# Graph attention and a mixture of experts: a rearranged first stage, adds straight into the output, and a later first block

## The edit

1. First stage: statistics, transposes and projections run tile by tile together. The raw x is transposed, the mean is taken out of the weights (a product with a constant matrix), and the rows are scaled by the reciprocal root on the way out of PSUM. Before, all statistics came first.
2. The check of the spread of scores moves into the edge stage, behind the first eight gathers; the list indices are loaded in the first stage.
3. The blocks are added straight to the output; the accumulator and the copy at the end are gone. An add waits for the block two before it, and for the one just before it only where the group or the expert changes (always in the first group); a third column of the block table holds the value waited for.
4. `BLK0` is 37 instead of 31, the places of the parts are new, and scatter and block table have places of their own. The third group's activation (neg, pos) stands at the steps of the first blocks.

```diff
-BLK0 = 31
-AT = [dict(scale=0, bias=1, stats=2, stats_b=3, root=4, norm=5, gamma=6, beta=7, neg=8, pos=9, add=10, columns=11,
-           again=12, again_b=13, root2=14, second=15, first_expert=16, second_expert=17, shares=18, places=19),
-      dict(scale=5, bias=5, stats=15, stats_b=15, root=20, norm=20, gamma=21, beta=22, neg=23, pos=24, add=25, columns=26,
-           again=26, again_b=27, root2=28, second=29, first_expert=31, second_expert=32, shares=33, places=34),
-      dict(scale=20, bias=20, stats=29, stats_b=30, root=33, norm=33, gamma=34, beta=34, neg=35, pos=35, add=35, columns=38,
-           again=38, again_b=39, root2=39, second=40, first_expert=42, second_expert=43, shares=44, places=45)]
-for begin in (36, 50, 64, 78):
-    AT.append(dict(scale=begin, bias=begin + 1, stats=begin + 2, stats_b=begin + 3, root=begin + 4, norm=begin + 5, gamma=begin + 7,
-                   beta=begin + 8, neg=begin + 9, pos=begin + 10, add=begin + 10, columns=begin + 13, again=begin + 13, again_b=begin + 14,
-                   root2=begin + 15, second=begin + 16, first_expert=begin + 18, second_expert=begin + 19, shares=begin + 20,
-                   places=begin + 21))
+BLK0 = 37
+AT = [dict(scale=0, bias=1, stats=2, root=4, norm=5, gamma=6, beta=7, neg=8, pos=9, add=10, store=11, columns=11, again=12, root2=14,
+           second=15, first_expert=16, second_expert=17, shares=18, places=19, scatter=19, table=19),
+      dict(scale=5, bias=5, stats=15, root=20, norm=20, gamma=21, beta=22, neg=23, pos=24, add=25, store=26, columns=26, again=26,
+           root2=28, second=29, first_expert=30, second_expert=30, shares=31, places=31, scatter=31, table=40),
+      dict(scale=20, bias=20, stats=32, root=33, norm=33, gamma=35, beta=36, neg=37, pos=38, add=38, store=43, columns=43, again=43,
+           root2=44, second=45, first_expert=46, second_expert=47, shares=48, places=48, scatter=49, table=49)]
+for begin in (50, 64, 78, 92):
+    AT.append(dict(scale=begin - 10, bias=begin - 9, stats=begin - 8, root=begin - 6, norm=begin - 2, gamma=begin, beta=begin + 1,
+                   neg=begin + 2, pos=begin + 3, add=begin + 4, store=begin + 8, columns=begin + 7, again=begin + 7, root2=begin + 8,
+                   second=begin + 9, first_expert=begin + 10, second_expert=begin + 11, shares=begin + 12, places=begin + 12,
+                   scatter=begin + 13, table=begin + 13))
+AT[3].update(scale=34)
+THIRDS = ((0, 1, 2), (3, 4), (5, 6))
...
+                    def store_table(g):
+                        sp.wait_ge(h_out, CH * (g + 1))
+                        sp.dma_start(table_tiles[:, g * CH:(g + 1) * CH, :], hs[:, (g % 2) * CH:(g % 2 + 1) * CH, 0:ROW]).then_inc(table_out, 16)
+                        sp.wait_ge(table_out, 16 * (g + 1))
...
+                    def high(t):
                         act.wait_ge(xT_done, t + 1)
-                        nc.scalar.activation(xn[:, j, :], xs[:, bass.ds(t, 1), :], ACT.Identity,
-                                             bias=nmr[:, bass.ds(t, 1)], scale=rstd[:, bass.ds(t, 1)]).then_inc(xn_ready, 1)
-
+                        if t >= CH:
+                            act.wait_ge(h_done, t - CH + 1)
+                        nc.scalar.activation(xTh[:, t % CH, :], ps_T[:, t % TB, 0:D], ACT.Identity).then_inc(xh_ready, 1)
+
+                    def scale_rows(t):
+                        g, j = t // CH, t % CH
+                        act.wait_ge(h_done, t + 1)
+                        act.wait_ge(rstd_ready, 1 + sum(lo <= g for lo, _ in ROOT_CHUNKS[1:]))
+                        if j == 0 and g >= 2:
+                            act.wait_ge(table_out, 16 * (g - 1))
+                            act.wait_ge(a_out, g - 1)
+                        nc.scalar.activation(hs[:, (g % 2) * CH + j, :], ps_h[:, t % HB, 0:HR], ACT.Identity,
+                                             scale=rstd[:, t:t + 1]).then_inc(h_out, 1)
...
-                    chunk_pairs(dve, statistics)
-                    dve.wait_ge(wg_in, 16)
-                    nc.vector.tensor_reduce(wg_mean[:], wg_all[:].rearrange("p d e -> p e d"), AX.X, ALU.add)
-                    dve.drain()
-                    nc.vector.tensor_scalar(wg_mean[:], wg_mean[:], 1.0 / D, None, ALU.mult)
-                    inverse_root(nc, meanvar[:, :, 1], roots, root_i, rstd[:])
...
+                    for t in range(TILES):
+                        low(t)
+                        if t < len(STATS_AT):
+                            for k in range(STATS_AT[t]):
+                                tile_stats(CH + sum(STATS_AT[:t]) + k)
+                        if 1 <= t <= len(STATS_AT):
+                            dve.drain()
+                            for k in range(STATS_AT[t - 1]):
+                                tile_mean(CH + sum(STATS_AT[:t - 1]) + k)
+                        for k in range(1, 4):
+                            if 0 <= t - ROOT_AT[k] <= NEWTON:
+                                root(k, t - ROOT_AT[k])
...
+                    def transpose(t):
+                        if t % CH == 0:
+                            pe.wait_ge(x_in[t // CH], 16)
+                        if t >= TB:
+                            pe.wait_ge(xT_ready, t - TB + 1)
+                        for k in range(KD):
+                            i = nc.tensor.transpose(ps_T[:, t % TB, k * P:(k + 1) * P], xs[:, t, k * P:(k + 1) * P], ident[:])
+                        i.then_inc(xT_done, 1)
+
+                    def project(t):
+                        if t >= HB:
+                            pe.wait_ge(h_out, t - HB + 1)
+                        pe.wait_ge(xT_ready, t + 1)
+                        for k in range(KD):
+                            high, low = (part[:, t % CH, k * P:(k + 1) * P] for part in (xTh, xTl))
+                            for n, (a, w) in enumerate(((high, w_high), (high, w_low), (low, w_high))):
+                                i = nc.tensor.matmul(ps_h[:, t % HB, 0:HR], a, w[:, k, :], start=(k + n == 0), stop=(k == KD - 1 and n == 2))
+                        i.then_inc(h_done, 1)
+
+                    pe.wait_ge(mean_ready, 2)
+                    transpose(0)
+                    transpose(1)
+                    pe.wait_ge(wsum_ready, 1)
...
+                    for k in range(KD):
+                        i = nc.tensor.matmul(ps_h[:, 0, 0:HR], mean_of[:], w_aug[:, k, :], start=k == 0, stop=k == KD - 1)
+                    i.then_inc(mean_done, 1)
...
+                    for t in range(TILES):
+                        if t + 2 < TILES:
+                            transpose(t + 2)
+                        project(t)
...
+                    for u in range(SLOTS - 1):
+                        pool.wait_ge(idx_in[u], 16)
+                        gather(u)
+                        if u == 0:
+                            pool.wait_ge(gmax_ready, 1)
+                            nc.gpsimd.partition_all_reduce(gmax_all[:], gmax[:], P, bass.bass_isa.ReduceOp.max).then_inc(gmax_done, 1)
+                    with where_wide(pool):
...
-            def copy_out(engine, half):
-
-                engine.wait_ge(added, 16 * NBLK)
-                for g in range(GRP):
-                    lo = g * TG * P + half * (TG * P // 2)
-                    rows = slice(lo, lo + TG * P // 2)
-                    engine.dma_start(out[rows, :].rearrange("(a b) d -> a (b d)", b=4), acc_dram[rows, :].rearrange("(a b) d -> a (b d)", b=4)).then_inc(copied, 16)
+            def block_added(engine, b):
+
+                engine.wait_ge(added[b % 2], 16 * (b // 2 + 1))
...
-                    sp.dma_start(acc_tiles[:, g * TG:(g + 1) * TG, :], S[:, g % 3, :, 0:D]).then_inc(x1_out[g % 3], 16)
+                    sp.dma_start(out_tiles[:, g * TG:(g + 1) * TG, :], S[:, g % 3, :, 0:D]).then_inc(x1_out[g % 3], 16)
...
                 def add_block(b):
                     g, k = stage_of(b)
+                    if k == 0:
+                        pool.wait_ge(table_ready, g + 1)
+                        x1_stored(pool, g)
                     pool.wait_ge(y_ready, b + 1)
-                    if k == 0:
-                        x1_stored(pool, g)
-                    if b:
-                        pool.wait_ge(added, 16 * b)
+                    if b >= 2:
+                        block_added(pool, b - 2)
+                    if b and (k == 0 or g == 0):
+                        block_added(pool, b - 1)
+                    elif b:
+                        least = 16 * ((b - 1) // 2)
+                        hold(pool, added[(b - 1) % 2], pool.value_load(btab[k:k + 1, g, 2:3], min_val=least, max_val=least + 16), pool_passed)
                     nc.gpsimd.indirect_dma_start(
-                        out=acc_dram, out_offset=bass.IndirectOffsetOnAxis(ap=xb[:, b % XB, D + 1:XW].bitcast(I32), axis=0),
-                        in_=yb[:, b % YB, :], in_offset=None, compute_op=ALU.add).then_inc(added, 16)
```

(143 more changed lines are left out.)

461 lines of the change are left out of this document (222 added, 239 removed).

## What the kernel has to compute

```python
x = x + gnn(layernorm(x), ...)
x = x + ffn(layernorm(x)[None], ...)[0]

def gnn(x, ...):                      # 4 heads of 64
    h_src = (x @ W_src).reshape(n, HEADS, OUT_DIM)
    a_src, a_dst = einsum(h_src, att_src), einsum(x @ W_dst, att_dst)
    e = leaky_relu(a_src[src] + a_dst[dst], 0.2)
    p = exp(e - segment_max(e, dst)[dst])
    alpha = p / segment_sum(p, dst)[dst]
    out = segment_sum(alpha * h_src[src], dst) + bias
    out = layernorm(out) * ln_gamma + ln_beta
    return where(out > 0, out, prelu_w * out)

def ffn(x, ...):                      # 8 experts of 256x512 and 512x256, the best 2 for each token
    topk_vals, topk_idx = top_k(x @ Wg + bg + bias, 2)
    w = softmax(topk_vals)
    return sum over the two experts of w * (relu(x @ W1[e] + b1[e]) @ W2[e] + b2[e])
```

## The kernel as it stood

| | |
|---|---|
| median of 3 runs | 1903.37 us (1898.09 to 1908.88) |
| the profiled execution | 1905.33 us, span 1903.7 us |
| granted TensorE clock, mean | 0.84 |
| TensorE busy | 1299.7 us, 68% |
| VectorE busy | 1078.3 us, 57% |
| GpSimd busy | 1064.4 us, 56% |
| ScalarE busy | 383.2 us, 20% |

### Profiler output for the unedited kernel

How to read it: one execution, slowest core, us unless ns; L and a number is a source line. 1 busy time by engine, 2 the same in 40 slices (tenths; PEclk the granted TensorE clock), 3 DMA queues, 4 the chain that set the end, 5 groups by cost and what they waited for, 6 DMA issues and landing times. The chain is left out here.

```text
span 1903.7 us, 29401 instructions
## 1 busy us (share of the span) xinstructions
PE 1299.7 (68%) x7123; PEld 1035.9 (54%) x7124; DVE 1078.3 (57%) x2381; ACT 383.2 (20%) x1013; POOL 1064.4 (56%) x1024
## 2 busy tenths in 40 slices
PE   0845556666777677778877883347776868679990
PEld 0733445445555556566666663236565757567770
DVE  7665545656566666666776777745554646342220
ACT  0730000000000000000000001234343525244440
POOL 0027777777777777777777750442526263543331
PEclk9977878878887878888898996578888879799995
DMA  6235555555555455554555558424525353543335
GB/s 197 78 109 154 152 142 161 160 151 138 154 161 154 143 150 160 153 155 138 154 162 152 138 150 303 151 70 86 119 54 131 56 115 54 111 81 76 59 54 151
DMA packets 154973, 249.35 MB, mean 131 GB/s; under 512 B 37008, under 2 KB 104465, under 8 KB 153832
## 3 DMA queue, kind: packets, MB, share of 16 engines
q0 software_dynamic: 62016, 135.73, 29.6%
q1 hardware_dynamic: 79474, 84.29, 14.4%
q10 hardware_dynamic: 13334, 27.83, 4.4%
HBM read 193.65 MB, written 61.68 MB: 134 GB/s over the span
## 5 line engine op out<-in xcount | busy, mean ns | idle before, releaser
L655 POOL DMA_INDIRECT msg<-h_src_table,idx x784 | 761.7, 972 | 247.2 <-issue 247.2
L875 PE MATMUL ps_agg<-msg,sel_e 128*128 128x260 f32 x2336 | 646.1, 442 | 73.4 <-DVE sel_e L773 73.4
L875 PEld LDWEIGHTS ps_agg<-msg,sel_e 128*128 128x128 f32 x2336 | 511.4, 223 | 186.6 <-DVE sel_e L773 91.5
L1100 POOL DMA_INDIRECT acc_dram<-yb,xb x105 | 167.9, 1599 | 336.0 <-ACT yb L1180 174.8
L749 DVE TENSOR_TENSOR msg<-msg,ps_w 128x2048 f32<-128x2048 f32 x98 | 223.4, 2280 | 0.3 <-ACT ps_w L665 0.3
L773 DVE SCALAR_TENSOR_TENSOR sel_e<-ps_col,block_base,dst_f 128x1024 f32<-128x1024 f32 x146 | 187.2, 1282 | 35.8 <-issue 35.8
L665 ACT ACTIVATE ps_w<-score 128x32 f32<-128x32 f32 x98 | 19.7, 201 | 905.4 <-DVE score L743 905.4
L1404 DVE TENSOR_TENSOR xTl<-ps_x,xTh 128x256 fp32r<-128x256 f32 x105 | 44.4, 423 | 254.2 <-ACT xTh L1174 254.0
L852 PE MATMUL ps_tab<-node_parts,sel_n 128*128 x1168 | 51.4, 176 | 196.1 <-DVE sel_n L716 189.0
L716 DVE TENSOR_SCALAR sel_n<-row_b,node_id 128x1024 bf16<-128x1024 int16 x146 | 69.5, 500 | 182.1 <-issue 177.3
L1089 POOL DMA_INDIRECT x_sorted<-xn,slot_i x98 | 120.2, 1226 | 71.8 <-DVE slot_i L1349 43.4
(11 more groups left out here) (196 smaller groups left out, 1754.9 us busy)
## 6 DMA issues: line engine op xcount, KB each, us to landing
row_b<-dst SPq DMA_DIRECT2D x98, 256.0 KB, 3.6
xb<-x_sorted SPq DMA_DIRECT2D x105, 129.0 KB, 2.1
msg<-h_src_table,idx POOLq DMA_INDIRECT x784
h<-in_W ACTq DMA_DIRECT2D x32, 256.0 KB, 3.5
w_dram<-w2s SPq DMA_DIRECT2D x32, 256.0 KB
h_src_table<-hs SPq DMA_DIRECT2D x7, 910.0 KB, 4.2
xs<-in_x SPq DMA_DIRECT2D x7, 896.0 KB, 5.7
acc_dram<-S SPq DMA_DIRECT2D x7, 896.0 KB, 4.1
```

The costliest lines, as they stand in the source:

```text
L655: nc.gpsimd.indirect_dma_start(out=msg[u][:, r, :], out_offset=None, in_=table, in_offset=bass.IndirectOffsetOnAxis(ap=idx[:, u, r:r + 1], ...
L875: m = nc.tensor.matmul(ps_agg[:, slot, 0:ROW], sel_e[:, slot, r, :], msg[u][:, r, :], start=r == 0, stop=r == ET - 1)
L1100: nc.gpsimd.indirect_dma_start(out=acc_dram, out_offset=bass.IndirectOffsetOnAxis(ap=xb[:, b % XB, D + 1:XW].bitcast(I32), axis=0), in_=yb ...
```

## Timing with the edit

Run time went down by 5.4%.

The changed kernel takes 1801.30 us (median of 4 runs, 1797.63 to 1804.18) against 1903.47 us (4 runs) for the kernel before: a ratio of 0.9462, 95% interval 0.943 to 0.9495, that is 102 us less. The profiled executions, on which all that follows rests, span 1802.5 and 1903.7 us, 101.2 us apart, at mean granted clocks of 0.843 and 0.84. A figure for one stretch comes from one trace of each kernel.

The account below looks back on a forecast made before the run. Each stage was taken to have its own bound: TensorE idle behind VectorE's statistics first, GpSimd's gather chain in the edge stage, add waits then TensorE in the last blocks. 1903 - 35 - 21 - 11 - 20 = 1816 us, range 1775 to 1850.

Parts of the forecast that it names:

- The first stage and the move of the maximum take 35 us off the path: First stage: TensorE starts 25 to 30 us sooner at 1.25 us a tile; maximum behind first gather, some 8; 35 us saved.
- The edge stage is a chain of gathers and simply moves: Edge stage: the GpSimd gather chain, 128.2 to 1128.4 us, keeps its 1000 us and starts sooner.
- Without the copy 21 us go: Kernel end: the copy to the output takes 23 us, a final wait of 2 us stays, 21 us saved.
- Two-deep adds give 0.5 us for each of 22 blocks, 11 us: Last blocks: TensorE sets the pace, about 3.9 us a block instead of some 4.3; 11 us saved.
- Six more steps ahead of the first block, and 20 us from the middle: Middle groups: shorter add waits and moved scatters give perhaps 4 us for each of five; least certain, given six more steps.
- The strongest way to the other side, 1920 us: VectorE makes the combined first stage as long as both parts; later first block and add-order waits outweigh the copy's 21 us.

## Looking back

### Why the prediction was right in sum and wrong in its terms

The time forecast was 1816 us in a range of 1775 to 1850; the kernel takes 1801.3. The sum held better than its terms, in us saved: first stage 35 forecast and 21.2 measured, copy 21 and 20.5, last group 11 and 20.1, middle groups 20 and 24.1, and 15.3 around the first block that had no term of its own: 87 and 101.2. That the sum came within 15 us is in part luck: 13.8 us too much in the first term stand against 28.5 too little in the last group, the middle and the exchange at the start.

**The main cause.** The 101 us lie in three places: 21.2 us ahead of the last stage (first stage rearranged, edge stage moved forward as a whole), 59.4 us in the last stage up to its last add, 20.5 us behind it (no copy to the output). The first and the last of these are read from marks of the two traces; no run put the first stage or the copy back. Within the last stage the order of work is the larger part: with BLK0 and the places of the kernel before put back alone, that stage took 36.5 us more; with the adds one deep again alone, 25.1 more; with both, 62.1 more, 727.2 us against 724.5 in the kernel before.

**"The first stage and the move of the maximum take 35 us off the path": too large, 21.2.** The 35 were some 27 for TensorE's earlier start at the old pace and 8 for the maximum. TensorE starts sooner than I said: projections at 20.3 us instead of 54.2, 34 us and not 25 to 30. Two steps failed. The first, the pace, nearly cancels against that. I kept 1.25 us a tile, read from a stretch in which VectorE had 13.2 us of work in 20. In the new kernel VectorE carries the statistics beside the projections (17.0 us busy of the 20 from 20 to 40 us), and TensorE gets through 106 instructions there instead of 129; once the statistics are done it gets through 67 in 10 us, the old pace. Then a single VectorE sum over the router's weights, 3.88 us long, which used to run ahead of the projections, holds TensorE for 2.92 us, and the granted clock is 0.82 in the 5 us around it. Of the 34 us 9 are lost, and the table's last store is issued 24.9 us sooner (92.4 against 117.3). That VectorE's load sets the pace is read from the windows; no run isolates it. The second step, the maximum, is the one that missed. I priced its move behind the first gathers as a gain of 8 us, from GpSimd's idle time of 8.62 us between the maximum and the first gather. From the last store to the first gather 4.6 us were gained, but in the trace of the kernel before other work lies in that place, and has left it: VectorE's node table, done at 123.5 us, and the index lists, issued at 124.97, 3.2 us ahead of the first gather. Against them stands a loss: GpSimd's first maximum over partitions comes with a pause of 5.8 us. In the kernel before it started 0.24 us behind its input after 114 us of idle time, so whatever its first use took was hidden there; now the pause stood in the gather chain, and the ninth gather was 23.5 us sooner, 1.4 less than the store. With a first, unused maximum added where GpSimd is idle, the pause left the chain, the ninth gather came 5.05 us sooner and the kernel took 1796.94 us, 0.9404 of the kernel before (interval 0.9382 to 0.9425) instead of 0.9462 (0.943 to 0.9495). The Trainium skill, GPSIMD Engine Reference, section 2.1 (Instruction dispatch), says that the first call to a freshly loaded kernel pays about 6 us for its code without a visible instruction; the 5.82 us here, and their move with the added instruction, agree. The wait ahead of the added instruction itself was longer, 11.37 us, and what else it holds is open.

**"The edge stage is a chain of gathers and simply moves": held nearly.** The chain from the first to the last gather takes 1003.5 us instead of 999.3, the difference being less than the stop in it. With the maximum put back ahead of the gathers, scores and aggregation started 10.2 us sooner, the ninth gather stood at 115.3 us instead of 115.05 and the last stage started at the same 1130.5 us: it was the gather chain's position that counted. From the ninth to the last gather the gain grows from 23.5 to 25.3 us, and from there to the last stage's start it falls to 21.2. That last piece took 24.5 us before and 28.5 after, and 24.0 to 30.2 in the variants, most of which have the same edge stage; what moves it is open.

**"Without the copy 21 us go": right, 20.5.** From the last add to the end it was 27.2 us and is 6.7. The forecast kept 2 us of the 23 for a final wait, which it read from no row; the traces leave about 3, as the copy was issued 3.8 us behind the last add.

**"Two-deep adds give 0.5 us for each of 22 blocks, 11 us": the mechanism was right, the size was not.** Put back alone, the one-deep wait costs 22.8 us in the last group and 2.1 in the five before it. Two factors were short. The saving runs over all 27 intervals between the last group's adds, not 22; and the mean interval was 122.1 / 27 = 4.52 us and is now 102.0 / 27 = 3.78, 0.74 less and not 0.5. Most of that second factor is the old interval, which I read as 4.3 us from a count of instructions in 50 us. The rest is TensorE's busy time for a block, 3.9 us, taken from a window in which it still waited: 44.86 us for 276 instructions. A window without gaps now has 50.00 us for 323, 5% less for each.

**"Six more steps ahead of the first block, and 20 us from the middle": the weak term, and the largest miss.** The five middle groups gave 24.1 us, near the estimate. I had named shorter add waits and scatters put elsewhere; the adds gave 2.1 us, and the places in the order the rest: with the old places put back alone the five groups take 436.8 us again, instead of 413.4 (437.5 before). In the old order TensorE waited 37 us, five times 7.5, for x to be added to a group before it could transpose it; that wait, which I had not named, is gone from the changed kernel and is back (37.7 us) when the old places are put back. But it is not the gain itself: the wait for the first scattered rows of each group grew, and over the five groups TensorE waits 90.0 us in all instead of 102.8. The other 11.3 us are TensorE's busy time, 323.4 us instead of 334.6 for nearly as many instructions; why each takes less is open. What I left without a number was the exchange at the start. The first add comes 15.8 us later behind the stage's start, since the second group is finished and scattered before it; the first group's seven blocks then take 40.0 us instead of 71.1. Before, GpSimd issued the second group's 14 scatters between their adds, and TensorE waited 24.0 us for the first rows of the second group; now that wait is 7.2 us. That is 15.3 us net. With the old places put back alone both numbers return: 92.3 us to the first add and 70.6 for the seven blocks. Of this part of the gain the forecast had nothing.

**Third group's activation behind the first block.** I gave this part no price. With that group's activation, from gamma to the adding of x, moved ahead of the first block, the first block's VectorE work stood 9.4 us later and the kernel ended 10.9 us later (span 1813.4 against 1802.5 us; median 1816.5 us, 0.9507 of the kernel before instead of 0.9462). The placing is worth about 10 us: no gain behind it made up for the delay, the eighth block's add was still 10.8 us later and the last one 10.9.

**"The strongest way to the other side, 1920 us".** It asked for a combined first stage as long as both parts, and for a later first block and waits of GpSimd that cost more than the copy. TensorE's part did become longer, by 9 us, not by the 34 us that the early start gave; and the later first block, 15.8 us, was more than paid back by the 31.1 us that the first group became shorter.

### What to carry to other kernels

Where a chain of waits runs to the end of the kernel and a change loosens it, the rate to put in its place is the next engine's pace without gaps, read from a stretch where it never waits; a rate read between its waits was 5% too slow here. Read the old interval from the distance of its own marks, not from a count. A pace read for a stage holds only while the engine that serves it keeps its load: add up what the new order puts beside it, single long instructions too. An instruction moved out of idle time into the critical chain can bring with it what its first use costs, as GpSimd's maximum brought 5.8 us here. Idle time marked "issue" ahead of it shows this only once it stands in the chain; one unused instruction of the kind in idle time tests for it, and took it away here.

### What was not expected of the hardware

- The first maximum over partitions on GpSimd pauses 5.8 us ahead of itself (5.75 to 6.02 us in five traces with it behind eight gathers), and a second one, with eight gathers just ahead of it, does not. Ahead of an unused first one at 16.06 us the idle time was 11.37 us.
